# A transformer block on eight cores: the up weights get a semaphore of their own, SyncE issues the transfers of the maxima's rows, and the steps stand in a new order

## The chip, the cores and the metric

The kernel runs on the 8 cores of one Trainium2 chip. Every core computes two of the sixteen sequences, and no data passes between cores. The time is that of one execution in device microseconds, taken on the slowest core; lower is better.

## What is computed

Cross attention with layer norm and rotary positions, then a layer norm, a gated depthwise convolution, a mixture of eight experts of which the two best count, an RMS norm and a small GELU network. The reference, cut to what matters:

```python
# x (16, 256, 256), context (16, 256, 256), 16 query heads of 16, 4 key heads
xn = layernorm(x)
Q, K = rope(xn @ w_q), rope(context @ w_k);  V = context @ w_v
probs = softmax(where(mask, Q @ K.T / 4, min))          # per head
x = x + (probs @ V) @ w_out
x2 = layernorm(x)
x1 = x2 + silu(pw_w @ causal_conv3(x2) + pw_b)
top2 of (x1 @ router_w + router_b) -> rw, softmax over the two, zero elsewhere
moe = sum_e rw[e] * silu(x1 @ expert_w[e] + expert_b[e])
h = rmsnorm(x1 + moe @ out_w + out_b) * norm_w
x = x + h + gelu(h @ down + down_b) @ up + up_b
```

## The kernel before

A core's 512 tokens are four tiles of 128 (`TILES`); tiles 0 and 1 belong to the first sequence, 2 and 3 to the second. Each engine runs one list of instructions in order. The list is made by a table, `AT`: it gives each step a number of beats, and each engine goes through the beats and emits the steps that are due. Only the order within an engine comes from it; across engines, semaphores decide.

SyncE (SP) and ScalarE (ACT) load the inputs by DMA. SP's list is: tokens and context of both sequences, `w_q`, a wait for the small loads of ACT, then `w_late` (840 KB: attention output, pointwise, router, MoE output and down weights), `w_experts` (2 MB), `w_up` (64 KB), biases, small columns and `norm_w`. After them stand only the two moves of `bias_row` and the four stores. `w_late` and `w_up` count on one semaphore, `w_late_in`, and who needs either waits for 32, which is both.

Attention goes tile by tile, and softmax subtracts the maximum of a row inside the matmul:

- TensorE (PE) does `scores`, eight per tile (L1143), and VectorE (DVE) takes each one's `maxima` (L872). `negate` turns them into two terms (L880, L882).
- `max_turn` (L1151) transposes the terms on PE; `max_rows` on ACT copies the result to `max_T` (L618) and issues a DMA (L681) that lays it as extra rows into `q_pair`.
- `scores_T` (L1164), eight per tile in two matmuls each, multiplies keys with these queries, so that the maximum is subtracted already; its first one of a tile waits for that DMA (`m_rows_in`). ACT takes the exponential (`exp_chunk`, L689) into `probs`, and `values` (L1177) multiplies with V. `o_turn`, `att_out` and the rest of the block follow per tile.

The expert weights and the MoE output weights are split on the chip into a high part (ACT, `late_first`, `experts_first`) and a remainder (GpSimd, POOL: `late_rest`, `experts_rest`). The keys of the second sequence are packed by `k_sums` (POOL), `k_first` (ACT), `k_rest` (POOL), `k_turn` (PE), `k_pack0` (ACT) and `k_pack1` (DVE). Many of ACT's copies share the line of one helper, L618, so that tiles tell them apart: `w_hi<-raw` of 512 columns is `late_first`, of 1024 `experts_first`. `keep_warm` puts matmuls on zeros into PE's list.

Of the kernel before, what the change touches and what calls it, by code (L numbers as in the profile page):

```python
# [23 lines left out]
P = 128  # L24
# [3 lines left out]
HID = D // 4  # L28
# [20 lines left out]
WARM_COLS = 256  # L49
FIRST_WARM = 18  # L50

WARM = (8, 9, 3, 2, 2, 5, 2)
MASKED = -float(2.0 ** 100)

# [3 lines left out]
for _name, _size in W_SIZES:  # L59
# [18 lines left out]

AT = {  # L80
    "bias_row": (90, 91),
    "store": (217, 219, 223, 225),
    "centre": (13, 15, 28, 36),
    "q_sum": (24, 29, 52, 64),
    "k_sums": (19, 37),
    "k_rest": (22, 41),
    "root1": (16, 42),
    "wk_permute": (11,),
    "q_rest": (27, 35, 61, 70),
    "key_cast": (14,),  # L90
    "qry_column": (21,),
    "fills": (31,),
    "bias_terms": (90,),
    "late_rest": (53,),
    "experts_rest": (56, 72, 74, 77, 80, 82, 85, 91),
    "root2": (88, 111, 138, 160),
    "route_gap": (115, 134, 162, 186),
    "routing": (135, 163, 181, 187),
    "root3": (173, 194, 213, 215),
    "residual": (179, 216, 218, 219),  # L100
    "ident_first": (85,),
    "wq_permute": (16, 17),
    "x_first": (15, 18, 31, 38),
    "k_first": (21, 39),
    "q_first": (25, 33, 60, 69),
    "k_pack0": (27, 29, 50, 61),
    "q_pack": (30, 32, 40, 52, 65, 72, 74, 75),
    "max_rows": (49, 70, 90, 110),
    "exp_chunk": (
        55, 56, 58, 59, 63, 64, 66, 68, 77, 78, 79, 81, 83, 84, 86, 87, 95, 97, 98, 100, 102, 103, 104, 109,  # L110
        116, 117, 121, 122, 125, 129, 131, 133),
    "o_copy": (73, 92, 113, 139),
    "on_first": (82, 101, 130, 150),
    "z_taps": (93, 118, 140, 165),
    "gate_tanh": (108, 128, 153, 175),
    "u_first": (111, 132, 160, 184),
    "route_tanh": (115, 152, 164, 187),
    "expert_silu": (137, 145, 146, 147, 151, 159, 161, 169, 170, 176, 180, 187, 194, 196, 198, 201),
    "mix_first": (158, 185, 206, 208),
    "square": (173, 193, 212, 214),  # L120
    "h_first": (183, 205, 217, 219),
    "gelu": (211, 214, 220, 221),
    "late_first": (35,),
    "experts_first": (43, 45, 47, 53),
    "ln1_stats": (11, 12, 23, 31),
    "masks": (14,),
    "ln1_scales": (19, 49),
    "key_column": (24,),
    "rope_k_part": (17, 35),
    "k_pack1": (28, 30, 56, 59),  # L130
    "rope_q_part": (20, 26, 50, 62),
    "maxima": (
        33, 37, 38, 40, 41, 42, 44, 45, 48, 52, 53, 55, 58, 61, 64, 66, 70, 72, 74, 76, 77, 80, 82, 83, 89,
        92, 94, 95, 97, 100, 104, 106),
    "negate": (47, 67, 88, 107),
    "normalise": (79, 98, 125, 142),
    "add_stats": (85, 108, 136, 158),
    "apply_norm": (90, 113, 140, 162),
    "conv": (101, 120, 146, 168),
    "silu_residual": (110, 129, 155, 179),  # L140
    "u_rest": (113, 141, 163, 185),
    "top_two": (114, 133, 160, 186),
    "mix": (144, 149, 151, 153, 166, 171, 174, 176, 187, 190, 192, 195, 197, 199, 202, 204),
    "mix_rest": (161, 189, 207, 209),
    "scale_h": (178, 201, 215, 217),
    "result": (216, 218, 219, 223),
    "scale_norm_w": (123,),
    "keep_warm": (14, 22, 35, 39, 42, 52, 61),
    "key_turn": (22,),
    "x_turn": (14, 17, 30, 38),  # L150
    "kv": (15, 32),
    "q_proj": (18, 23, 46, 60),
    "k_turn": (26, 27, 44, 52),
    "q_turn": (28, 29, 37, 50, 64, 64, 72, 74),
    "scores": (
        31, 35, 36, 39, 40, 41, 43, 44, 45, 49, 49, 53, 55, 59, 61, 63, 70, 70, 73, 75, 77, 79, 79, 83, 86,
        91, 93, 94, 96, 99, 99, 102),
    "max_turn": (48, 69, 89, 108),
    "scores_T": (
        54, 55, 56, 58, 62, 63, 65, 66, 75, 76, 78, 80, 82, 83, 85, 86, 95, 96, 97, 98, 101, 101, 104, 107,  # L160
        115, 115, 119, 123, 123, 127, 128, 133),
    "values": (66, 70, 87, 89, 108, 111, 129, 135),
    "o_turn": (77, 93, 124, 141),
    "on_turn": (81, 100, 128, 149),
    "att_out": (83, 102, 133, 155),
    "x2_turn": (92, 114, 142, 166),
    "pointwise": (104, 125, 149, 172),
    "router": (113, 131, 158, 183),
    "experts": (116, 120, 137, 142, 145, 152, 159, 162, 166, 175, 178, 184, 187, 193, 196, 200),
    "mix_turn": (157, 182, 203, 206),  # L170
    "mix_out": (169, 190, 208, 210),
    "h_turn": (181, 204, 216, 218),
    "down": (204, 205, 218, 220),
# [16 lines left out]
def build(nc, a, out):  # L190
# [11 lines left out]
    with ctx:  # L202
# [118 lines left out]
        for i in range(TILES):  # L321
# [19 lines left out]
        names = """x_in0 x_in1 ctx_in0 ctx_in1 key_in tok_in w_kv_in w_q_in rope_q_in rope_k_in w_late_in wx_in bias_in bias_clear small_in  # L341
# [64 lines left out]
        @block.sync  # L406
        def _(sp):
            sp.dma_start(x[:, 0], a["x_tok"][0]).then_inc(S["x_in0"], 16)
            sp.dma_start(ctx_T[:, 0], a["ctx_T"][0]).then_inc(S["ctx_in0"], 16)
            sp.dma_start(raw[:, 0:EARLY], a["w_q"]).then_inc(S["w_q_in"], 16)  # L410
            sp.dma_start(x[:, 1], a["x_tok"][1]).then_inc(S["x_in1"], 16)
            sp.dma_start(ctx_T[:, 1], a["ctx_T"][1]).then_inc(S["ctx_in1"], 16)
            sp.wait_ge(S["key_in"], 16)
            sp.wait_ge(S["tok_in"], 16)
            sp.wait_ge(S["rope_k_in"], 16)
            sp.wait_ge(S["rope_q_in"], 16)
            sp.dma_start(raw[:, EARLY:LATE], a["w_late"]).then_inc(S["w_late_in"], 16)
# [196 lines left out]
        def _(act):  # L614
# [130 lines left out]
            for beat in range(BEATS):  # L745
# [286 lines left out]
        def _(pe):  # L1032
# [355 lines left out]
```

## Time and profile before

| what | us |
|---|---|
| median of 3 runs (118.66 to 120.91) | 118.9 |
| the profiled execution, its own time | 118.06 |
| span of its slowest core, core 5, first to last instruction | 116.3 |
| spans of the eight cores | 110.7 to 116.3 |
| core 5 busy: PE, DVE, ACT, POOL | 105.0, 75.9, 64.5, 50.6 |

All times inside the profile count from the start of the core's span; 1.76 us of the profiled execution lie outside the span of core 5. The profile page shows the slowest core; the other seven can be asked for in the same trace.

### The profile page before, as it was taken

The numbers are of one execution on the slowest core, as the hardware profiler recorded it, in microseconds if no ns is written. First come the engines' busy times: TensorE is split into PE (matmuls) and PEld (weight loads), VectorE is DVE, ScalarE is ACT, GpSimd is POOL, SyncE is SP. The second block draws the span as 40 slices with busy tenths as digits, with TensorE's granted clock in tenths as the row PEclk, the third lists the DMA queues.
The fourth block names the chain that finished last, engine by engine and source line by source line (L and its number), as shares of the span: only waits on it lengthen the run. The fifth ranks groups of instructions, "written<-read, shape, count | busy, mean of one in ns | idle before, by whom it ended". The sixth has DMA issues, their size and how long they took to land.

```text
span 116.3 us, 1923 instructions; the slowest of 8 cores (110.7 to 116.3 us)
## 1 busy us (share of the span) xinstructions
PE 105.0 (90%) x613; PEld 79.5 (68%) x613; DVE 75.9 (65%) x187; ACT 64.5 (55%) x137; POOL 50.6 (43%) x100
## 2 busy tenths in 40 slices
PE   6929889709999999999999999999999999999991
PEld 4728676308778558656948865888879788878660
DVE  5846697823869579778973444697649849764332
ACT  0405274069298978858667568563465252556450
POOL 6967689313282299870031006200351656300660
PEclk9995999985599999999999999999999999999999
DMA  2881398910000000000000000000000000000022
GB/s 49 218 218 56 95 336 293 348 27 0 4 2 0 0 11 6 0 13 1 0 6 6 0 0 0 0 0 0 0 6 3 0 0 0 3 0 0 6 90 90
DMA packets 3258, 5.48 MB, mean 47 GB/s; under 512 B 1264, under 2 KB 2352, under 8 KB 3120
## 3 DMA queue, kind: packets, MB, share of 16 engines
q1 hardware_dynamic: 2384, 5.03, 14.0%
q10 hardware_dynamic: 864, 0.33, 1.2%
q8 instruction: 5, 0.08, 0.3%
q14 instruction: 5, 0.04, 0.1%
HBM read 4.74 MB, written 0.52 MB: 45 GB/s over the span
## 4 chain that ended last, share of the span: by engine, by line
PE 63%; DMA 18%; ACT 7%; DVE 3%; ACTq 2%; POOL 2%; issue 2%; SPq 1%; POOLq 0%
DMA raw<-in_w_up 11%; DMA rope_q<-in_rope_q 7%; PE bank L1164 7%; PE bank L1177 7%; PE bank L1037 6%; PE bank L1039 6%; PE bank L1038 6%; PE bank L1143 5%; PE bank L1043 4%; PE bank L1214 3%; PE bank L1048 3%; PE bank L1198 3%; DVE raw L959 3%; PE bank L1080 2%; PE bank L1118 2%
## 5 line engine op out<-in xcount | busy, mean ns | idle before, releaser
L872 DVE TENSOR_REDUCE mx<-bank 128x2 f32<-128x512 f32 x32 | 21.2, 688 | 8.5 <-PE bank L1143 8.4
L689 ACT ACTIVATE probs<-bank 128x512 f32<-128x512 f32 x32 | 18.1, 597 | 4.2 <-PE bank L1164 3.6
L1037 PE MATMUL bank<-w_hi,q_tok 128*128 128x512 f32 (+1 forms) x40 | 15.5, 387 | 0.0
L959 DVE SCALAR_TENSOR_TENSOR raw<-raw,rw 128x256 f32<-128x256 f32 x28 | 13.6, 484 | 2.3 <-ACT raw L727 1.1
L1038 PE MATMUL bank<-w_lo,q_tok 128*128 128x512 f32 (+1 forms) x40 | 14.9, 372 | 0.0
L1039 PE MATMUL bank<-w_hi,q_tok 128*128 128x512 f32 (+1 forms) x40 | 14.9, 372 | 0.0
L1143 PE MATMUL bank<-kz,q_pair 128*128 128x512 f32 x32 | 14.2, 484 | 0.6 <-DVE mx L872 0.5
L1164 PE MATMUL bank<-q_pair,kz 128*128 128x256 f32 x64 | 13.3, 305 | 0.4 <-ACT probs L689 0.2
L727 ACT ACTIVATE raw<-bank 128x512 f32<-128x512 f32 x16 | 9.4, 601 | 6.5 <-PE bank L1043 4.4
L1164 PEld LDWEIGHTS bank<-q_pair,kz 128*128 128x128 f32 x64 | 10.2, 189 | 2.2 <-ACT probs L689 1.2
L1043 PE MATMUL bank<-bias_rows,ones_b 128*128 128x512 f32 (+3 forms) x28 | 10.5, 375 | 0.0
L508 POOL TENSOR_TENSOR w_lo<-raw,w_hi 128x512 fp32r<-128x512 f32 x8 | 10.0, 1282 | 0.1
L1124 PE MATMUL bank<-warm 128*128 128x256 bf16 x49 | 8.5, 331 | 1.1 <-POOL warm L455 1.1
L451 POOL TENSOR_SCALAR rstd<-mv 128x1 f32<-128x1 f32 (+1 forms) x6 | 1.4, 232 | 17.6 <-DVE mv L903 17.4
L1037 PEld LDWEIGHTS bank<-w_hi,q_tok 128*128 128x128 f32 x40 | 7.5, 189 | 2.1 <-issue 1.0
L1039 PEld LDWEIGHTS bank<-w_hi,q_tok 128*128 128x128 f32 x40 | 7.5, 188 | 1.4
L1177 PE MATMUL bank<-probs,v_aug 128*32 128x512 f32 x64 | 8.3, 603 | 0.0
L1143 PEld LDWEIGHTS bank<-kz,q_pair 128*128 128x128 f32 x32 | 6.1, 207 | 3.3 <-DVE mx L872 2.3
L1038 PEld LDWEIGHTS bank<-w_lo,q_tok 128*128 128x128 f32 x40 | 7.5, 189 | 1.1
L618 ACT ACTIVATE w_hi<-raw 128x1024 fp32r<-128x1024 f32 (+1 forms) x5 | 4.6, 968 | 5.7 <-DMA raw<-in_w_up 5.7
L1124 PEld LDWEIGHTS bank<-warm 128*128 128x128 bf16 x49 | 5.7, 120 | 3.0 <-POOL warm L455 1.1
L452 POOL TENSOR_TENSOR rstd<-rstd,minus_half 128x1 f32<-128x1 f32 (+1 forms) x10 | 6.4, 643 | 0.8
(129 smaller groups left out, 208.3 us busy)
## 6 DMA issues: line engine op xcount, KB each, us to landing
raw<-in_w_experts SPq DMA_DIRECT2D x1, 2048.0 KB, 12.6
raw<-in_w_late SPq DMA_DIRECT2D x1, 840.0 KB, 6.4
x<-in_x_tok SPq DMA_DIRECT2D x2, 256.0 KB, 5.8
ctx_T<-in_ctx_T SPq DMA_DIRECT2D x2, 256.0 KB, 6.7
out_y<-probs SPq DMA_DIRECT2D x4, 128.0 KB, 1.7
raw<-in_w_q SPq DMA_DIRECT2D x1, 256.0 KB, 7.7
w_kv<-in_w_kv ACTq DMA_DIRECT2D x1, 128.0 KB, 4.0
norm_w<-in_norm_w SPq DMA_DIRECT2D x1, 128.0 KB, 10.0
```

Source lines behind the costliest of these rows:

```text
L508: g.tensor_tensor(wx_part(w_lo, c, WX_RESTS), wx_part(raw, c, WX_RESTS), wx_part(w_hi, c, WX_RESTS).bitcast(F32), ALU.subtract).then_inc(S ...
L689: s_.activation(probs[:, kt, grp], ST_BANK[m % 2], ACT.Exp).then_inc(S["exp_ready"], 1)
L872: v.tensor_reduce(mx[:, i].rearrange("p (a y) -> p a y", a=2)[:, :, c], S_BANK[n % 2].rearrange("p (a n) -> p a n", a=2), axis=AX.X, op=AL ...
L959: v.scalar_tensor_tensor(acc[i], ys[n % 4][:, k], weight, acc[i], ALU.mult, ALU.add).then_inc(S["comb_step"], 1)
L1037: t.matmul(dst, l_hi, r_hi, start=start, stop=False)
L1038: t.matmul(dst, l_hi, r_lo, start=False, stop=False)
L1039: return t.matmul(dst, l_lo, r_hi, start=False, stop=stop)
L1043: return t.matmul(dst, ones_b[0:rows, :], bias_rows[0:rows, at:at + n], start=False, stop=True)
L1124: t.matmul(WARM_AT, warm[:, 0:P], warm, start=True, stop=True)
L1143: t.matmul(S_BANK[n % 2], q_pair[:, s, c, q * P:(q + 1) * P], keys_of(s, c % NG), start=True, stop=True).then_inc(S["s_mm"], 1)
L1164: last = t.matmul(ST_BANK[m % 2][:, half * T:(half + 1) * T], kz[:, s, K_SLOTS[grp][half], kt * P:(kt + 1) * P], q_pair[:, s, grp::NG, q * ...
L1177: last = t.matmul(PV_BANK[32 * grp:32 * grp + 32], v_aug[:, s, kt, grp], probs[:, kt, grp], start=(kt == 0), stop=(kt == NT - 1))
```

## The change

`w_up` counts on a new semaphore, `w_up_in`. `late_first` and `att_out` wait for 16 on `w_late_in`, which is `w_late` alone, and `up` waits for `w_up_in`. `max_rows` on ACT becomes `max_copy`, without the DMA; the DMA is issued by SP, behind a wait for the copy. All of `AT` has new numbers, and the matmuls on zeros are dealt out anew (26 before the first real matmul become 32, and the later groups of 9, 3, 2, 2, 5, 2 become 7, 1, 4, 2, 1).

```diff
-WARM = (8, 9, 3, 2, 2, 5, 2)
+WARM = (14, 7, 1, 4, 2, 1)
 AT = {
-    "k_first": (21, 39),
+    "k_first": (23, 48),
...
-            sp.dma_start(raw[0:HID, UP_AT:EXPERTS_AT], a["w_up"]).then_inc(S["w_late_in"], 16)
+            sp.dma_start(raw[0:HID, UP_AT:EXPERTS_AT], a["w_up"]).then_inc(S["w_up_in"], 16)
...
+            def max_rows(i):
+                s, q = seq(i)
+                sp.wait_ge(S["mT_ready"], i + 1)
+                sp.dma_start(q_pair[MAX_ROW::HALF_BLOCK, s, :, q * P:(q + 1) * P].bitcast(F32),
+                             max_T[:, i].bitcast(F32)).then_inc(S["m_rows_in"], 16)
...
             for beat in range(BEATS):
+                for i in due("max_rows", beat):
+                    max_rows(i)
                 for n in due("bias_row", beat):
                     bias_row(n)
...
             def late_first(_):
-                act.wait_ge(S["w_late_in"], 32)
+                act.wait_ge(S["w_late_in"], 16)
...
-            def max_rows(i):
-                s, q = seq(i)
+            def max_copy(i):
                 act.wait_ge(S["mT_mm"], i + 1)
                 copy(max_T[:, i], MT_AT, "mT_ready")
-                act.wait_ge(S["mT_ready"], i + 1)
-                s_.dma_start(q_pair[MAX_ROW::HALF_BLOCK, s, :, q * P:(q + 1) * P].bitcast(F32),
-                             max_T[:, i].bitcast(F32)).then_inc(S["m_rows_in"], 16)
...
             def att_out(i):
-                pe.wait_ge(S["w_late_in"], 32)
+                pe.wait_ge(S["w_late_in"], 16)
...
             def up(i):
+                pe.wait_ge(S["w_up_in"], 16)
                 pe.wait_ge(S["gl_ready"], i + 1)
```

What the new table does is shown at three places, in rows of the engines' lists (line, operation, what it writes and reads; numbered buffers). The lines of the kernel after are 5 to 9 higher.

ScalarE before, from the second packed query half of tile 0 (`q_pair<-bank1`) to the first maxima's rows. `q_tok<-qf1` is `q_first`(1), `k_tok<-kf1` is `k_first`(1), `xT3` the copy of the fourth tile's transposed input.

```order
L618 ACTIVATE q_pair<-bank1 128x4x128
L618 ACTIVATE q_tok<-qf1 128x64x8
L618 ACTIVATE w_hi<-raw 128x512
L618 ACTIVATE xT3<-bank6 128x256
L618 ACTIVATE k_tok<-kf1 128x20x16
L618 ACTIVATE q_pair<-bank7 128x4x128
L618 ACTIVATE w_hi<-raw 128x1024 x3
L618 ACTIVATE max_T<-bank7 32x128
L681 DMA q_pair<-max_T 4x8x128
L618 ACTIVATE kz<-bank5 64x4x128
```

ScalarE after, the same stretch.

```order
L627 ACTIVATE q_pair<-bank1 128x4x128
L627 ACTIVATE w_hi<-raw 128x512
L627 ACTIVATE q_tok<-qf1 128x64x8
L627 ACTIVATE xT2<-bank5 128x256
L627 ACTIVATE xT3<-bank6 128x256
L627 ACTIVATE q_pair<-bank7 128x4x128
L627 ACTIVATE w_hi<-raw 128x1024 x2
L627 ACTIVATE k_tok<-kf1 128x20x16
L627 ACTIVATE q_pair<-bank2 128x4x128
L627 ACTIVATE max_T<-bank7 32x128
L627 ACTIVATE w_hi<-raw 128x1024 x2
L627 ACTIVATE kz<-bank5 64x4x128
```

`late_first` (`w_hi`, 512 columns) stands one place earlier, `xT3` and `q_pack`(2) (`q_pair<-bank7`) now stand ahead of the first `experts_first` (`w_hi`, 1024 columns), and `k_first`(1) behind two of them.

TensorE before, from the seventh score of tile 0 to the first turn of the maxima; `bank5<-ident,k_tok` is `k_turn`(2), the first turn of the second sequence's keys.

```order
L1143 MATMUL bank0<-kz,q_pair 128x512
L1095 MATMUL bank5<-ident,k_tok 128x128 x4
L1143 MATMUL bank1<-kz,q_pair 128x512
L1143 MATMUL bank0<-kz,q_pair 128x512
L1080 MATMUL bank6<-w_qp,xT2 128x256 x2
L1151 MATMUL bank7<-ident,neg_max 32x128
```

TensorE after, from the seventh score to the first `scores_T` (L1169); the twelfth score is the last before `k_turn`(2).

```order
L1148 MATMUL bank0<-kz,q_pair 128x512
L1129 MATMUL bank4<-warm 128x256 x4
L1148 MATMUL bank1<-kz,q_pair 128x512
L1123 MATMUL bank2<-ident,q_tok 128x128 x4
L1129 MATMUL bank4<-warm 128x256 x2
L1148 MATMUL bank0<-kz,q_pair 128x512
L1148 MATMUL bank1<-kz,q_pair 128x512
L1156 MATMUL bank7<-ident,neg_max 32x128
L1085 MATMUL bank6<-w_qp,xT2 128x256 x2
L1148 MATMUL bank0<-kz,q_pair 128x512
L1148 MATMUL bank1<-kz,q_pair 128x512
L1100 MATMUL bank5<-ident,k_tok 128x128 x4
```

The turn of the second sequence's keys moved from ahead of the eighth score to behind the twelfth.

TensorE before at the maxima of tile 3: from their turn (L1151) over the values of tile 2 (L1177), the router of tile 0 and a turn to the first `scores_T` of tile 3 (L1164).

```order
L1151 MATMUL bank7<-ident,neg_max 32x128
L1177 MATMUL bank4<-probs,v_aug 32x512 x8
L1222 MATMUL bank5<-raw,mid0 128x8 x2
L1043 MATMUL bank5<-bias_rows,ones_b 128x8
L1048 MATMUL bank6<-ident,mid1 128x128 x2
L1164 MATMUL bank2<-q_pair,kz 128x256 x2
```

TensorE after, the same stretch.

```order
L1156 MATMUL bank7<-ident,neg_max 32x128
L1203 MATMUL bank6<-raw,mid1 128x256 x2
L1182 MATMUL bank4<-probs,v_aug 32x512 x4
L1227 MATMUL bank5<-raw,mid0 128x8 x2
L1048 MATMUL bank5<-bias_rows,ones_b 128x8
L1169 MATMUL bank2<-q_pair,kz 128x256 x2
```

Between the turn and its use stand one `att_out` (L1203), half of the values and the router, where all the values, the router and a turn stood.

## Rows read from the trace of the kernel before

**Rows 1.** Spans and mean granted TensorE clock of the cores.

```profile
core 3: 115.8 us, clock 0.980
core 4: 110.7 us, clock 1.000
core 5: 116.3 us, clock 0.956
```

**Rows 2.** Chain of waits, core 5, 11 to 26 us: start, us, what.

```profile
11.93 12.35 DMA raw<-in_w_up
```

**Rows 3.** ScalarE, core 5: start, us, operation, tiles, count, idle before and its releaser.

```profile
24.31 0.63 ACT L618 ACTIVATE w_hi<-raw 128x512 fp32r<-128x512 f32 x1 [5.69 <-DMA raw<-in_w_up]
...
25.11 0.46 ACT L618 ACTIVATE k_tok<-kf 128x320 fp32r<-128x320 f32 x1
25.47 0.59 ACT L618 ACTIVATE q_pair<-bank 128x512 fp32r<-128x512 f32 x1
25.94 2.95 ACT L618 ACTIVATE w_hi<-raw 128x1024 fp32r<-128x1024 f32 x3
30.23 0.27 ACT L618 ACTIVATE max_T<-bank 32x128 fp32r<-32x128 f32 x1 [1.34 <-PE bank L1151]
30.53 0.96 ACTq L681 DMA_DIRECT2D q_pair<-max_T  x1
```

**Rows 4.** TensorE, core 5: the turn of the second sequence's keys.

```profile
26.31 1.11 PE L1095 MATMUL bank<-ident,k_tok 128*128 128x128 f32 x4 [2.99 <-POOL k_tok L571]
```

**Rows 5.** TensorE, first L1164 of cores 3, 4 and 5, in this order.

```profile
32.44 0.47 PE L1164 MATMUL bank<-q_pair,kz 128*128 128x256 f32 x2 [0.45 <-ACT q_pair L618]
27.53 0.47 PE L1164 MATMUL bank<-q_pair,kz 128*128 128x256 f32 x2 [0.39 <-ACT q_pair L618]
33.14 0.40 PE L1164 MATMUL bank<-q_pair,kz 128*128 128x256 f32 x2
```

**Rows 6.** Stretches of core 5: length, busy (count) per engine, PE clock, DMA share, GB/s.

```profile
26.30:32.50 6.20, 6.19 (x23) 4.94 (x24) 3.78 (x9) 3.76 (x6) 2.20 (x4) 0.53 0.01 3
32.50:100.00 67.50, 67.10 (x414) 51.11 (x412) 47.74 (x124) 44.45 (x98) 27.12 (x55) 1.00 0.01 2
```

**Rows 7.** SP's issues, core 5: start, us of the issue.

```profile
11.09 0.33 SPq L417 DMA_DIRECT2D raw<-in_w_late  x1
11.46 0.43 SPq L418 DMA_DIRECT2D raw<-in_w_experts  x1
```

**Rows 8.** The DMA table of core 5: KB each, us from issue to landing.

```profile
raw<-in_w_experts SPq DMA_DIRECT2D x1, 2048.0 KB, 12.6
raw<-in_w_late SPq DMA_DIRECT2D x1, 840.0 KB, 6.4
...
bias_rows<-bias_t SPq DMA_DIRECT2D x2, 11.5 KB, 2.4
```

**Rows 9.** VectorE, core 5: the first three maxima of tile 0.

```profile
17.77 0.69 DVE L872 TENSOR_REDUCE mx<-bank 128x2 f32<-128x512 f32 x1
...
19.69 1.28 DVE L872 TENSOR_REDUCE mx<-bank 128x2 f32<-128x512 f32 x2
```

**Rows 10.** Around the maxima of tile 3, core 5, TensorE and ScalarE.

```profile
55.91 1.02 PE L1198 MATMUL bank<-raw,mid 128*128 128x256 f32 x4
...
58.37 0.27 PE L1151 MATMUL bank<-ident,neg_max 128*32 128x128 f32 x1
58.57 1.93 PE L1177 MATMUL bank<-probs,v_aug 128*32 128x512 f32 x16
...
61.33 0.72 PE L1164 MATMUL bank<-q_pair,kz 128*128 128x256 f32 x4
...
59.06 0.25 ACT L618 ACTIVATE max_T<-bank 32x128 fp32r<-32x128 f32 x1
59.34 0.53 ACTq L681 DMA_DIRECT2D q_pair<-max_T  x1
```

**Rows 11.** A stretch of core 0, columns as in Rows 6.

```profile
23.00:26.00 3.00, 1.06 (x7) 0.97 (x8) 0.33 (x2) 3.00 (x6) 1.46 (x3) 1.00 0.00 0
```

More of the change, by code:

```diff
@@ L80 @@
 AT = {
[L81 to L103, printed above, removed]
-    "k_first": (21, 39),
[L105 to L108, printed above, removed]
-    "exp_chunk": (
-        55, 56, 58, 59, 63, 64, 66, 68, 77, 78, 79, 81, 83, 84, 86, 87, 95, 97, 98, 100, 102, 103, 104, 109,
-        116, 117, 121, 122, 125, 129, 131, 133),
@@ L112 @@
[L112 to L131, printed above, removed]
-    "maxima": (
[L133 to L154, printed above, removed]
+    "max_rows": (51, 72, 87, 110),
+    "bias_row": (73, 88),
+    "store": (216, 219, 224, 225),
+    "centre": (13, 14, 30, 34),
+    "q_sum": (25, 31, 55, 66),
+    "k_sums": (20, 42),
+    "k_rest": (24, 49),
+    "root1": (18, 35),
+    "wk_permute": (15,),
+    "q_rest": (28, 37, 59, 69),
+    "key_cast": (16,),
+    "qry_column": (17,),
@@ new lines @@
+    "fills": (95,),
+    "bias_terms": (67,),
+    "late_rest": (126,),
+    "experts_rest": (50, 53, 61, 63, 71, 74, 76, 99),
+    "root2": (93, 114, 139, 158),
+    "route_gap": (116, 141, 176, 190),
+    "routing": (123, 160, 176, 191),
+    "root3": (174, 196, 208, 215),
+    "residual": (199, 210, 212, 218),
+    "ident_first": (88,),
+    "wq_permute": (17, 18),
+    "x_first": (19, 20, 37, 37),
+    "k_first": (23, 48),
+    "q_first": (27, 35, 58, 68),
+    "k_pack0": (29, 30, 55, 59),
@@ new lines @@
+    "q_pack": (32, 33, 42, 49, 64, 69, 74, 75),
+    "max_copy": (50, 72, 87, 110),
+    "exp_chunk": (
+        56, 60, 62, 63, 65, 67, 70, 72, 79, 80, 82, 83, 85, 87, 89, 90, 92, 94, 97, 98, 102, 103, 106, 107,
+        115, 122, 124, 125, 129, 130, 131, 133),
+    "o_copy": (78, 96, 113, 140),
+    "on_first": (84, 105, 126, 150),
+    "z_taps": (100, 117, 143, 168),
+    "gate_tanh": (109, 128, 158, 179),
+    "u_first": (110, 142, 160, 180),
+    "route_tanh": (123, 147, 176, 191),
+    "expert_silu": (137, 138, 141, 148, 159, 163, 164, 165, 174, 176, 184, 191, 195, 197, 202, 203),
@@ new lines @@
+    "mix_first": (162, 183, 201, 209),
+    "square": (173, 194, 208, 214),
+    "h_first": (194, 206, 217, 219),
+    "gelu": (213, 213, 220, 221),
+    "late_first": (34,),
+    "experts_first": (44, 46, 51, 53),
+    "ln1_stats": (11, 12, 24, 33),
+    "masks": (16,),
+    "ln1_scales": (21, 40),
+    "key_column": (26,),
+    "rope_k_part": (19, 40),
+    "k_pack1": (30, 31, 57, 59),
+    "rope_q_part": (22, 27, 52, 63),
+    "maxima": (
+        34, 36, 37, 38, 42, 44, 45, 47, 49, 50, 54, 56, 60, 62, 65, 67, 70, 72, 73, 75, 76, 78, 80, 83, 85,
+        87, 89, 94, 96, 98, 101, 105),
@@ new lines @@
+    "negate": (48, 69, 84, 107),
+    "normalise": (81, 99, 120, 147),
+    "add_stats": (91, 112, 137, 156),
+    "apply_norm": (95, 117, 141, 161),
+    "conv": (102, 122, 150, 170),
+    "silu_residual": (110, 129, 159, 180),
+    "u_rest": (114, 143, 165, 184),
+    "top_two": (115, 136, 173, 190),
+    "mix": (139, 144, 148, 153, 164, 166, 174, 176, 182, 185, 188, 191, 197, 200, 203, 205),
+    "mix_rest": (163, 187, 202, 210),
+    "scale_h": (178, 199, 211, 217),
+    "result": (212, 218, 219, 223),
@@ L155 @@
+    "scale_norm_w": (116,),
+    "keep_warm": (16, 25, 33, 45, 47, 64),
+    "key_turn": (18,),
+    "x_turn": (16, 19, 32, 35),
+    "kv": (16, 38),
+    "q_proj": (20, 22, 50, 59),
+    "k_turn": (27, 29, 53, 54),
+    "q_turn": (30, 31, 41, 46, 63, 67, 73, 73),
     "scores": (
-        31, 35, 36, 39, 40, 41, 43, 44, 45, 49, 49, 53, 55, 59, 61, 63, 70, 70, 73, 75, 77, 79, 79, 83, 86,
-        91, 93, 94, 96, 99, 99, 102),
-    "max_turn": (48, 69, 89, 108),
+        33, 34, 36, 37, 40, 41, 44, 45, 47, 48, 52, 52, 56, 57, 65, 66, 67, 71, 71, 74, 75, 77, 79, 80, 83,
+        85, 89, 93, 95, 97, 100, 104),
@@ L159 @@
+    "max_turn": (49, 70, 86, 108),
     "scores_T": (
[L160 to L173, printed above, removed]
+        55, 58, 61, 62, 64, 65, 67, 72, 78, 79, 81, 82, 84, 85, 88, 89, 91, 92, 96, 96, 99, 100, 104, 105,
+        114, 120, 120, 124, 128, 128, 131, 132),
+    "values": (68, 75, 89, 93, 102, 111, 129, 135),
+    "o_turn": (79, 97, 119, 145),
+    "on_turn": (83, 101, 125, 149),
+    "att_out": (86, 109, 132, 153),
+    "x2_turn": (98, 118, 144, 163),
@@ L174 @@
+    "pointwise": (105, 125, 155, 176),
+    "router": (113, 134, 162, 184),
+    "experts": (115, 121, 137, 141, 146, 149, 157, 163, 166, 172, 178, 184, 187, 193, 196, 201),
+    "mix_turn": (161, 183, 200, 207),
+    "mix_out": (170, 190, 205, 211),
+    "h_turn": (182, 204, 216, 218),
+    "down": (208, 210, 218, 220),
     "up": (213, 215, 221, 222),
@@ L339, in build @@
         LAST_BANK = [bank[(7, 4)[i % 2]] for i in range(TILES)]
-        names = """x_in0 x_in1 ctx_in0 ctx_in1 key_in tok_in w_kv_in w_q_in rope_q_in rope_k_in w_late_in wx_in bias_in bias_clear small_in
+        names = """x_in0 x_in1 ctx_in0 ctx_in1 key_in tok_in w_kv_in w_q_in rope_q_in rope_k_in w_late_in w_up_in wx_in bias_in bias_clear small_in
             id_ready va_ones half_ready ones_ready warm_ready kt_filled qt_filled kz_clear wk_perm wq_perm z_zero w_hi_ready w_lo_ready wx_hi_ready wx_lo_ready ident_cast norm_ready
@@ L759, in _ @@
                     q_pack(n)
-                for i in due("max_rows", beat):
-                    max_rows(i)
+                for i in due("max_copy", beat):
+                    max_copy(i)
                 for m in due("exp_chunk", beat):
```

## The prediction, made before the changed kernel ran

> **What bounds the kernel now.** I read the cores first, then the chain of waits, then the stretch that the chain names, and last the rest of the span.
>
> The eight cores run the same program, and yet their spans differ by 5.6 us: core 4 needs 110.7, core 5 116.3 [rows 1]. The metric takes the slowest, so what core 4 doesn't lose is what can be won. The chain of core 5 names it: one piece is a DMA of 12.35 us, the up weights, that lands at 11.93 + 12.35 = 24.28 [rows 2]. They are needed at the very end of the block; but ScalarE's `late_first` waits for both loads of `w_late_in`, stands still for 5.69 us and starts at 24.31 [rows 3]. Behind it in ScalarE's list is `k_first`(1), at 25.11, and TensorE stands 2.99 us until the turn of those keys at 26.31 [rows 4], ahead of the eighth score of tile 0. So the maxima of tile 0 are late, their copy starts at 30.23, its DMA is issued at 30.53 [rows 3], and the first `scores_T` runs at 33.14 [rows 5].
>
> From there on everything takes equally long on every core: 116.3 - 33.14 = 83.16 on core 5, 110.7 - 27.53 = 83.17 on core 4, 115.8 - 32.44 = 83.36 on core 3 [rows 1, 5]. The reason is TensorE: between 32.5 and 100 it is busy for 67.10 of 67.50 us at full clock [rows 6]. The span is the time of the first `scores_T` and 83.2 more. The change is judged by that one instant on the slowest core, and by whether the new order keeps the 83.2.
>
> **The wait for the up weights.** With the new semaphore `late_first` needs `w_late` alone, which lands at 11.09 + 6.4 = 17.49 [rows 7, 8], before ScalarE used to come to it: the 5.69 us at that place are gone. But the next wait is near. Two `experts_first` now stand ahead of `k_first`(1), of the fourth packed query half and of the copy of the maxima, and they need `w_experts`, which lands at 11.46 + 12.6 = 24.06 [rows 7, 8], only 0.22 us before the up weights did. ScalarE will stand still again, five rows further down. What is won is not the wait; it is that less stands between its end and the copy of the maxima.
>
> Before, copy and landing are 30.23 - 24.28 = 5.95 us apart, with the keys' turn, the eighth score, its maximum and the query projection in between. After, all eight scores of tile 0, and four of tile 1, stand ahead of the keys' turn. VectorE has the eighth maximum early: in the trace before the first starts at 17.77 and the second, behind a rope step, at 19.69; seven at 1.28 / 2 = 0.64 end at 24.2 [rows 9], which is no later than 24.06 by anything that matters, since ScalarE still has 2.8 us of rows ahead of the copy. These are two `experts_first` (2 x 2.95 / 3 = 1.97), `k_first`(1) (25.47 - 25.11 = 0.36) and a `q_pack` (25.94 - 25.47 = 0.47) [rows 3]. The copy starts at 24.06 + 2.80 = 26.86 instead of 30.23: **3.37 us** earlier. The keys' turn comes 1.20 us after `k_first`(1), as before (26.31 - 25.11) [rows 3, 4], at 24.06 + 1.97 + 1.20 = 27.2; its two groups cost TensorE 1.11 each at the most and are done by 29.4, in time for the rows of maxima.
>
> **The DMA on SP.** From the copy's start to the first `scores_T` core 5 took 33.14 - 30.23 = 2.91 us [rows 3, 5]; for tile 3 it was 61.33 - 59.06 = 2.27 [rows 10], with TensorE's other work inside, so the trip is no longer than that. SP has no row for this transfer. Its nearest is `bias_rows`, the same kind of move inside the core's memory: 2.4 from issue to landing [rows 8], which with the 0.25 us of the copy is 2.65. I take 2.7, between 2.27 and 2.91. First `scores_T` at 26.86 + 2.70 = 29.56: **3.58 us** earlier in all. ScalarE no longer issues (0.96 us here, 0.53 at tile 3 [rows 3, 10]); that is counted at nothing, because behind the first `scores_T` ScalarE has 44.45 us of work in 67.5 [rows 6]. On SP the issues stand between the moves of the biases and ahead of the stores, and SP has nothing else to do there.
>
> **The rest in a new order.** The same 12 scores, four query turns, four key turns and three query projections lie ahead of the first `scores_T` in both lists, so the same work remains. A new order can hardly gain on TensorE, idle for 0.40 us in 67.5 [rows 6], but it can lose. One place looks worse: the maxima of tile 3. From their turn to their use TensorE had 61.33 - 58.37 = 2.96 us of work. Now half of the values is missing (1.93 / 2 = 0.97) and a turn, and an `att_out` is new (at most 1.02) [rows 10]: 2.6 to 2.9 remain. The trip needs 59.06 - 58.37 = 0.69 to the copy and 2.27 to 2.7 behind it, so 3.0 to 3.4. TensorE stands for 0.1 to 0.8; I take 0.5. The matmuls on zeros stay as good as equal in number (49 before, 47 after; 47 and 46 of them ahead of the first `scores_T`, where TensorE has gaps). `att_out` and `up` wait for loads that landed by 24.3, so these edits cost nothing; they would cost a wait only if used before that.
>
> **The sum**, against the profiled execution of 118.06 us: 118.06 - 3.58 + 0.50 = **115.0**. The median of the runs stands 0.84 higher, at 118.9. On that scale the forecast is **115.8**, 2.6% less. With the short trip (2.27) and no stall at tile 3 it would be 114.9, with the long one (2.91) and 0.8 there 116.3.
>
> **Rival 1: the clock.** On core 5 TensorE ran at half clock, 1.2 GHz, after it had waited for the keys: 0.53 granted from 26.3 to 32.5, with 6.19 of 6.20 us busy [rows 6]. After the change TensorE still waits for `w_experts`: between its twelfth score (about 25.8, two maxima behind the negation) and 29.56 it has only the two key turns. If the clock falls there, the half-clock stretch reaches beyond the first `scores_T`, where nothing hides it: half of such a stretch, 3.1 us, costs 1.55, all of it 3.1. That gives 117.4, and 118.9 at worst. Against it: core 0 was busy for 1.06 of 3.00 us and kept 1.00 [rows 11]. The Trainium skill ("TensorE: Matmul & The Clock Gate", section "HAM oscillation — how this bites in real kernels") says that a wait for a DMA between groups of matmuls makes the next group start cold; by that rule this rival would be the forecast. Core 5's 0.53 agrees with it, core 0's 1.00 does not.
>
> **Rival 2: the wait only changes its name.** If something that I place ahead of the wait slips behind it (the query turn of tile 1, say), the copy keeps its 5.95 us and only the 0.22 us between the two landings are won: 118.7. The order speaks against it, since every row that makes the maxima of tile 0 stands ahead of the wait.
>
> **Rival 3, slower than before: the trip by SP.** Each of the four tiles' rows of maxima has a `scores_T` in line behind it, and the spare time is used up already at tiles 0 and 3. If the trip takes longer on SP, every tile pays. The 3.1 us of the forecast are gone when each is 0.8 longer, 3.5 us instead of 2.7; at 1.5 longer it is 115.8 + 6.0 = 121.8. For it: SP's queue carries all the large loads. Against it: `bias_rows` lands in 2.4 by the same queue, and after 26.3 the queues move 3 GB/s, so nothing lies ahead [rows 6, 8]. No row here shows a small transfer behind a large one.
>
> **How the numbers follow.** Two per cent, about what a measurement of this kernel can tell from no change, is 2.4 us: faster means below 116.5. The forecast (114.9 to 116.3) has 0.62 and lies nearly whole in faster; rival 1 (116.6 to 118.9) has 0.25, most of it within 2%; rival 2 has 0.06, within; rival 3 has 0.07, most of it slower. Together: faster 0.62, same 0.33, slower 0.05. The range reaches from 114.0 (the forecast's lower end, less some of the gaps that the old order left at the end of the span) to 118.0, which takes in two thirds of rival 1.
>
> **What the profile after would show.** ScalarE: `late_first` without a wait near 18, then an idle stretch ended by `raw<-in_w_experts` near 24 on core 5. The copy of the maxima near 26.9 and SP's issue right behind it. First `scores_T` near 29.6 on the slowest core, and span less that instant still 83 to 84 on all cores. The spread of the cores stays, since the landing of `w_experts` sets it as that of the up weights did. The prediction is wrong if the first `scores_T` is not some 5.5 us behind the landing of `w_experts`, if the rest is over 84.5, or if the clock row shows half clock behind the first `scores_T`.

## The result, and the profile after

The kernel after takes **114.71 us** (median of 4 runs, 114.21 to 114.83), the kernel before, on the same chip, 119.51 (118.66 to 120.91). The ratio is 0.961, with a 95% interval of 0.953 to 0.970: faster by 3.9%. Executions that fell in a slower state of the chip are left out of every ratio, and of the medians in the section on the experiments. Forecast were 115.8, with a range of 114.0 to 118.0. The profiled execution took 114.83; the forecast on its scale was 115.0. The sum came out close, but partly by luck: three of its numbers were off, two too high and one too low, and the misses nearly cancel. The runs below show which.

Spans and clocks of the cores after:

```profile
core 2: 109.4 us, clock 1.000
core 3: 113.0 us, clock 1.000
...
core 6: 113.0 us, clock 0.985
core 7: 109.4 us, clock 1.000
```

The spread is 3.6 us now, against 5.6 before [rows 1]. The chain of waits of core 6, the slowest (start, us, what):

```profile
11.30 13.62 DMA raw<-in_w_experts
...
25.90 1.04 ACT w_hi L627
26.95 0.36 ACT k_tok L627
27.30 0.48 ACT q_pair L627
...
27.96 1.92 DMA q_pair<-max_T
29.93 0.80 PE bank L1169 x2
```

The expert weights, landing at 11.30 + 13.62 = 24.92, stand where the up weights stood [rows 2]. Behind them come two conversions (the row is the second's), the keys, the queries, the copy of the maxima, its DMA and the first `scores_T`. ScalarE of the same core, to compare with [rows 3] (start, us, operation, tiles, count, idle before and its releaser):

```profile
17.28 0.64 ACT L627 ACTIVATE w_hi<-raw 128x512 fp32r<-128x512 f32 x1
...
24.94 2.00 ACT L627 ACTIVATE w_hi<-raw 128x1024 fp32r<-128x1024 f32 x2 [3.33 <-DMA raw<-in_w_experts]
...
27.69 0.25 ACT L627 ACTIVATE max_T<-bank 32x128 fp32r<-32x128 f32 x1
27.84 1.99 ACT L627 ACTIVATE w_hi<-raw 128x1024 fp32r<-128x1024 f32 x2
29.74 0.57 ACT L627 ACTIVATE kz<-bank 64x512 fp32r<-64x512 f32 x1
```

`late_first` waits for nothing any more. ScalarE stands at `experts_first`, and the copy comes 27.69 - 24.92 = 2.77 us after the landing, where it was 5.95. TensorE around the first `scores_T`, on core 6 and then on core 2, against [rows 4, 5]:

```profile
28.05 1.09 PE L1100 MATMUL bank<-ident,k_tok 128*128 128x128 f32 x8 [2.13 <-POOL k_tok L580]
29.93 0.80 PE L1169 MATMUL bank<-q_pair,kz 128*128 128x256 f32 x2 [0.78 <-DMA q_pair<-max_T]
```

```profile
26.72 0.63 PE L1100 MATMUL bank<-ident,k_tok 128*128 128x128 f32 x4 [0.37 <-DVE rq L870]
27.11 0.48 PE L1169 MATMUL bank<-q_pair,kz 128*128 128x256 f32 x2
```

Core 6 waits for the rows of maxima, and by the chain for the landing. Core 2, where the same weights land at 20.92, starts at 27.11 without a wait, and the key turn right ahead waits 0.37 us for VectorE, not for the landing. That is the floor of this order, 2.8 us ahead of core 6.

The stretches behind it (length, busy and count per engine, granted clock of TensorE, DMA share, GB/s), first core 6, then core 2, against [rows 6]:

```profile
29.90:33.00 3.10, 3.07 (x11) 2.67 (x11) 1.50 (x3) 2.48 (x5) 2.19 (x4) 0.54 0.00 0
33.00:36.00 3.00, 3.00 (x22) 2.48 (x21) 1.88 (x4) 2.42 (x5) 3.00 (x4) 1.00 0.00 0
```

```profile
27.10:36.00 8.90, 8.82 (x58) 6.42 (x56) 7.65 (x15) 7.49 (x17) 7.21 (x10) 1.00 0.01 2
```

Core 6 runs the first 3.1 us behind its gap at half clock (1.2 of 2.4 GHz). Its rest, span less first `scores_T`, is 83.07; core 2's is 109.4 - 27.11 = 82.29. Before, it was 83.2 at full clock [rows 1, 5].

### The profile page after: what moved, and what is told of

Its sections match the earlier page's. It is cut to its first block, busy times and chain, and to the rows that moved or that the text cites. A ratio compares the mean times of both kernels' runs of the same rounds, so it can differ in the third digit from the quotient of the medians.

```text
span 113.0 us, 1923 instructions; the slowest of 8 cores (109.4 to 113.0 us)
## 1 busy us (share of the span) xinstructions
PE 101.4 (90%) x611; PEld 77.2 (68%) x611; DVE 76.2 (67%) x187; ACT 63.7 (56%) x137; POOL 49.7 (44%) x100
## 4 chain that ended last, share of the span: by engine, by line
PE 68%; DMA 21%; ACT 3%; DVE 2%; issue 2%; ACTq 2%; POOL 1%; SPq 0%; DVEq 0%
DMA raw<-in_w_experts 12%; PE bank L1169 8%; PE bank L1042 8%; DMA rope_q<-in_rope_q 7%; PE bank L1044 7%; PE bank L1043 7%; PE bank L1182 7%; PE bank L1148 5%; PE bank L1048 4%; PE bank L1053 3%; PE bank L1219 3%; PE bank L1203 3%; PE bank L1272 2%; DMA q_pair<-max_T 2%; PE bank L1123 2%
## 5 line engine op out<-in xcount | busy, mean ns | idle before, releaser
L1148 PE MATMUL bank<-kz,q_pair 128*128 128x512 f32 x32 | 14.1, 468 | 0.5 <-DVE mx L877 0.5
L1169 PE MATMUL bank<-q_pair,kz 128*128 128x256 f32 x64 | 13.3, 311 | 0.8 <-DMA q_pair<-max_T 0.8
L1169 PEld LDWEIGHTS bank<-q_pair,kz 128*128 128x128 f32 x64 | 10.7, 197 | 3.9 <-DMA q_pair<-max_T 1.9
```

The source lines that it names most:

```text
L1148: t.matmul(S_BANK[n % 2], q_pair[:, s, c, q * P:(q + 1) * P], keys_of(s, c % NG), start=True, stop=True).then_inc(S["s_mm"], 1)
L1169: last = t.matmul(ST_BANK[m % 2][:, half * T:(half + 1) * T], kz[:, s, K_SLOTS[grp][half], kt * P:(kt + 1) * P], q_pair[:, s, grp::NG, q * ...
```

## The experiments

In what follows L is the landing of the expert weights, F the first `scores_T`, the trip is F less the start of the maxima's copy, and the rest is the span less F. A late core is one where the landing L holds up the copy; on an early core it doesn't. Each ratio is to the kernel before on the same chip, and times are medians.

**The semaphore alone**, on the kernel before:

```diff
-            sp.dma_start(raw[0:HID, UP_AT:EXPERTS_AT], a["w_up"]).then_inc(S["w_late_in"], 16)
+            sp.dma_start(raw[0:HID, UP_AT:EXPERTS_AT], a["w_up"]).then_inc(S["w_up_in"], 16)
# and the three waits as after; everything else as before
```

Expected: 

> The kernel before with the new semaphore alone (old order, ACT issues). Theory (span = first scores_T + 83.2, and the first scores_T = landing of w_experts + what ACT's list has between it and the copy of the maxima + the trip): late_first runs near 18 without a wait, the keys' turn is no longer late, and three experts_first (2.95 us) stand between the landing and the copy, so copy = landing + 2.95 and first scores_T = landing + 5.7, against landing + 8 to 9 before on the late cores. Time about 115.5 to 116.0, 3% below before, some 1 us above the kernel after. Rival (the new order made the gain, the semaphore only allows it): within 1% of before.

Measured: 115.91 (115.50 to 116.57, 4 executions), ratio 0.981 (0.976 to 0.986). That is the theory's time, and about half of what the whole change gains. The distances are the theory's too: on the late cores the copy stands 2.85 to 2.9 behind L, and the rest is 83.2 to 83.5 on the six cores that kept full clock (84.65 and 84.95 on the two that didn't). Its profiled execution took 117.93, so only such distances are used of it. What it teaches more is in ScalarE's list of core 2, and in the first `scores_T` below it (the last row, TensorE):

```profile
29.50 0.25 ACT L618 ACTIVATE max_T<-bank 32x128 fp32r<-32x128 f32 x1
29.78 1.10 ACTq L681 DMA_DIRECT2D q_pair<-max_T  x1
30.98 0.59 ACT L618 ACTIVATE kz<-bank 64x512 fp32r<-64x512 f32 x1 [1.23 <-issue]
31.48 0.58 ACT L618 ACTIVATE q_pair<-bank 128x512 fp32r<-128x512 f32 x1
...
32.20 0.48 PE L1164 MATMUL bank<-q_pair,kz 128*128 128x256 f32 x2 [2.65 <-ACT q_pair L618]
```

The issue takes 1.10 us of ScalarE, and `scores_T` waits for a query copy (`q_pair<-bank`) that stands behind it, not for the DMA. The trip of the old order, 2.7 here, is ScalarE's queue. [Rows 5] said so on cores 3 and 4.

**SyncE's issue alone**, on the kernel before (`max_rows` split into a copy on ACT and a DMA on SP; old semaphore, old order).

Expected: 

> The kernel before with the issue on SP alone (old semaphore, old order). Theory: the wait for the up weights and all behind it stay, the trip from copy to first scores_T shrinks from 2.7 to 2.9 us to about 2.2; time 0.3 to 0.7 us below before, which is inside 1%. Rival (freeing ACT of the issues is what shortens the part behind the first scores_T from 83.2 to 82.3): that part becomes 82.3, time 1.2 to 1.5 us below before.

Measured: 117.92 (117.19 to 118.88), ratio 0.998 (0.994 to 1.003): no difference that stands out. The trip falls to 2.24 to 2.34 on six cores (2.6 on the other two), the rest stays at 82.95 to 83.4, and the copy remains 4.7 to 6.3 behind L. So the rival, a rest of 82.3, didn't come.

**Both, in the old order.**

Expected: 

> The kernel before with the semaphore and the issue on SP, in the old order. Theory: first scores_T = landing of w_experts + 5.2, rest 83.2 as in the old order: 0.5 us less than with the semaphore alone, and about 0.8 us more than the kernel after, which has 0.2 us less ahead and 0.9 us less behind. Rival (the new order is needed): well above the kernel after, by 2 us or more.

Measured: 115.54, from two executions only (115.36 and 115.72), too few for a ratio; the kernel before had 118.2 on this chip. That is near the theory's time, and not the rival's. On the late cores the copy is 2.85 to 2.88 behind L, the trip 2.22 to 2.27, the rest 82.9 to 83.4, and 84.24 on core 4, which has half clock behind F. Now TensorE waits for the DMA (core 4):

```profile
29.56 0.50 PE L1168 MATMUL bank<-q_pair,kz 128*128 128x256 f32 x2 [1.83 <-DMA q_pair<-max_T]
```

**The new order with the old wait**: the kernel after, but `late_first` and `att_out` wait for the up weights as well.

```diff
             def late_first(_):
                 act.wait_ge(S["w_late_in"], 16)
+                act.wait_ge(S["w_up_in"], 16)
```

Expected: 

> The kernel after, but late_first and att_out wait for the up weights too, as before. Theory: ACT stands at late_first until the up weights land (about 24.3 on the late cores); behind it now stand q_first(1), xT2, xT3 and a q_pack, on which the query turn and four scores of tile 0 depend, so the copy of the maxima is some 6 us behind the landing and the first scores_T 8 us or more: time within 1.5% of before, perhaps above it. Rival (the new order made the gain): close to the kernel after, 114.7 to 115.5.

Measured: 120.32, ratio 1.019 (1.006 to 1.032): 1.9% above the kernel before. ScalarE and TensorE of core 5:

```profile
24.34 0.63 ACT L627 ACTIVATE w_hi<-raw 128x512 fp32r<-128x512 f32 x1 [6.45 <-DMA raw<-in_w_up]
...
33.40 0.27 ACT L627 ACTIVATE max_T<-bank 32x128 fp32r<-32x128 f32 x1 [0.69 <-PE bank L1157]
...
26.01 2.05 PE L1065 MATMUL bank<-w_kv,ctx_T 128*128 128x128 f32 x8 [6.01 <-ACT xT L627]
```

In the new order both last `xT` copies stand behind `late_first`, and TensorE, with scores of tile 0 further down its list, stands 6.01 us for them. So a wait there costs more than it did, and more than the expectation had: the copy is 8.3 to 9.7 behind L, where the kernel before has 4.7 to 6.4 and some 6 were expected. The rest is 82.3 to 82.4 on all eight cores. So the new order needs the semaphore.

**After, with ScalarE issuing again**: the semaphore and the new order without SyncE's part.

```diff
             def max_copy(i):
+                s, q = seq(i)
                 act.wait_ge(S["mT_mm"], i + 1)
                 copy(max_T[:, i], MT_AT, "mT_ready")
+                act.wait_ge(S["mT_ready"], i + 1)
+                s_.dma_start(q_pair[MAX_ROW::HALF_BLOCK, s, :, q * P:(q + 1) * P].bitcast(F32),
+                             max_T[:, i].bitcast(F32)).then_inc(S["m_rows_in"], 16)
```

Expected: 

> The kernel after, with the transfers of the maxima's rows issued by ScalarE again, everything else as after. Theory (SyncE's issue shortens only the trip from the copy of the maxima to the first scores_T): the trip goes from the 2.20 to 2.24 us of the trace after back to about 2.7, the rest behind the first scores_T stays near 82.3 at full clock, the time is some 0.5 us above the kernel after, about 115.2. Rival (ScalarE's relief is what shortens the rest): the rest returns to 83.2 and the time is 116 or more. Second rival (the issue doesn't matter at all in this order): trip 2.2 and 114.7.

Measured: 115.40 (114.94 to 116.12), ratio 0.972 (0.964 to 0.980). The time is near the theory's 115.2, but the theory fell on both of its distances: the trip is 2.20 to 2.25 on the late cores, as with SyncE, and the rest is 83.3 to 83.8, as the first rival had it. To compare it with the kernel after on one chip, both ran again.

Expected of it: 

> The kernel after with the transfers of the maxima's rows issued by ScalarE, again, beside the kernel after on one chip. Theory (in the new order the 0.96 us of each issue on ScalarE stand between the maxima and the conversions, key columns and exponentials behind them): trip 2.2, rest 83.3 to 83.8 against 82.3, time 1.0 us above the kernel after. Rival (the difference between the two was one of chips): both within 0.3 us.

Expected of the kernel after: 

> The kernel after once more, unchanged, on the same chip as the others of this call: 114.7, rest 82.3 at full clock and up to 83.2 with half clock behind the first scores_T.

Measured: 115.93 with ScalarE's issue (0.982, 0.975 to 0.988) and 114.21 without (0.967, 0.962 to 0.973); the two intervals don't meet. The cause, in ScalarE's rows of an early core each, first with ScalarE's issue (core 0 of its first run), then the kernel after (core 2):

```profile
24.52 0.27 ACT L619 ACTIVATE max_T<-bank 32x128 fp32r<-32x128 f32 x1 [0.18 <-PE bank L1152]
24.82 1.10 ACTq L682 DMA_DIRECT2D q_pair<-max_T  x1
25.97 2.01 ACT L619 ACTIVATE w_hi<-raw 128x1024 fp32r<-128x1024 f32 x2 [1.18 <-issue]
27.88 0.57 ACT L619 ACTIVATE kz<-bank 64x512 fp32r<-64x512 f32 x1
28.35 0.58 ACT L690 ACTIVATE probs<-bank 128x512 f32<-128x512 f32 x1
```

```profile
24.53 0.27 ACT L627 ACTIVATE max_T<-bank 32x128 fp32r<-32x128 f32 x1 [0.19 <-PE bank L1156]
24.70 1.99 ACT L627 ACTIVATE w_hi<-raw 128x1024 fp32r<-128x1024 f32 x2
26.59 0.57 ACT L627 ACTIVATE kz<-bank 64x512 fp32r<-64x512 f32 x1
27.63 0.60 ACT L694 ACTIVATE probs<-bank 128x512 f32<-128x512 f32 x1 [0.46 <-PE bank L1169]
```

F is 27.10 and 27.11. With the issue everything behind the copy comes 1.3 us later, the exponentials start 0.72 later, and TensorE waits for them; without it ScalarE waits for TensorE. TensorE's waits of the first kernel behind F (us in total, times, longest) name them; in the kernel after this row is missing:

```profile
PE bank L1165 <- ACT probs L690: 0.8, 2, 0.5
```

Rest 83.4 against 82.29: ScalarE's issue is worth 1.1 us there, and these waits are 0.8 of it. The Trainium skill ("DMA: Bandwidth & Descriptors", section "Issuing engines are not separate DMA queues") says that issuing from another engine saves only the sequencer's time for the issue, and that this is usually small beside the DMA itself. The traces agree that the DMA itself gains nothing, as the trip is 2.2 by either engine in this order. They don't agree that the issue is small: it took 0.96 to 1.10 us beside the 1.92 of the DMA, on a queue that was full.

**After, with the conversions behind the copy of the maxima**:

```diff
-    "experts_first": (44, 46, 51, 53),
+    "experts_first": (50, 56, 60, 66),
```

Expected: 

> The kernel after, with the four ScalarE steps experts_first put at beats 50, 56, 60 and 66 instead of 44, 46, 51 and 53, so that the first of them stands behind the copy of the maxima and nothing that leads to the first scores_T stands behind the landing of the experts' weights. Theory (on the late cores that landing, 24.5 to 25.5 us, sets the first scores_T through ScalarE's queue): the first scores_T comes at 27.1 to 27.6 on all cores, as on the early cores of the trace after, the spread of the spans goes, they are 109.5 to 110.5, and the time is 111 to 112. Rival (the experts' weights are waited for elsewhere on the way, or ScalarE's conversions run late into the scores): the first scores_T is early but idle time of 1 to 3 us shows behind it, and the time is 113.5 to 115.

Measured: 114.34 (114.28 to 114.67), ratio 0.963 (0.957 to 0.969). F is 27.1 on five cores although L is up to 24.68 there: the landing sets F only through ScalarE's queue. But the rest is 84.0, the rival's side. TensorE of core 2:

```profile
30.82 0.51 PE L1169 MATMUL bank<-q_pair,kz 128*128 128x256 f32 x2 [0.84 <-ACT probs L694]
...
32.25 0.51 PE L1169 MATMUL bank<-q_pair,kz 128*128 128x256 f32 x2 [0.38 <-ACT probs L694]
```

Three conversions of 1.05 us now stand between exponentials, and TensorE waits for the exponentials. It is the same lesson as ScalarE's issue: 1 us in this place is paid.

**After, with 14 more matmuls on zeros in the gap** ahead of the key turns:

```diff
-WARM = (14, 7, 1, 4, 2, 1)
+WARM = (14, 7, 1, 4, 2, 1, 14)
-    "keep_warm": (16, 25, 33, 45, 47, 64),
+    "keep_warm": (16, 25, 33, 45, 47, 64, 53),
```

Expected: 

> The kernel after, with 14 more of TensorE's matmuls on zeros put into its gap ahead of the first scores_T. Theory (the half clock behind the first scores_T on cores 0, 4 and 6 follows from the gap): the granted clock is 1.00 behind the first scores_T on the late cores too, the rest is 82.3 on all cores, and the slowest core gains 0.3 to 0.7 us, time 114.0 to 114.4. Rival (the half clock has nothing to do with the gap): some late cores still show it, rest 82.8 to 83.2 there, time 114.7 as after; a cost of the extra matmuls would show as a later first scores_T, up to 0.5 us.

Measured: 114.72 (113.53 to 114.85), ratio 0.962 (0.951 to 0.973), as after. The stretch of 3 us behind F, on core 2 of this kernel and on core 2 of the kernel after run again:

```profile
30.10:33.10 3.00, 2.30 (x12) 1.90 (x12) 2.17 (x5) 2.64 (x6) 2.11 (x4) 1.00 0.00 0
```

```profile
29.80:32.80 3.00, 2.95 (x9) 2.58 (x10) 1.52 (x3) 2.49 (x5) 2.10 (x4) 0.50 0.00 0
```

With the gap filled the clock is 1.00 there on all eight cores and the rest 82.1 to 82.6. That fits the theory but is one execution with four late cores, and unfilled gaps don't always cost the clock. In the four traces of this order with the gap left open (both of the kernel after, both with ScalarE's issue), TensorE waited 1.60 to 2.46 us ahead of the key turns on the six cores that show half clock behind F; four other cores waited 1.75 to 2.48 us and kept 1.00, and no core that waited less lost it. So a wait goes before every half clock here, but doesn't always bring one. The time doesn't fall: the extra matmuls put F of the early cores back by 1.0, which costs nothing, and the slowest core is the one with the latest landing (25.43), which would gain some half a microsecond by it.

**After, with the conversions where ScalarE has room**:

```diff
-    "experts_rest": (50, 53, 61, 63, 71, 74, 76, 99),
+    "experts_rest": (57, 61, 63, 71, 78, 78, 99, 99),
-    "late_first": (34,),
-    "experts_first": (44, 46, 51, 53),
+    "late_first": (40,),
+    "experts_first": (51, 52, 77, 91),
```

Expected: 

> The kernel after, with ScalarE's four experts_first at beats 51, 52, 77 and 91 (the first two right behind the copy of tile 0's maxima, the others in idle places of ScalarE at 36.5 and 43.4 us), GpSimd's experts_rest behind them at 57, 61, 63, 71, 78, 78, 99 and 99, and late_first at 40 instead of 34. Theory (the first scores_T of the late cores hangs on the landing of the experts' weights only through ScalarE's queue, and the rest grows only where conversions crowd ScalarE right behind the first scores_T): first scores_T at 27.1 to 27.3 on all cores, rest 82.3 to 82.8, spans 109.4 to 110.2, time 111.2 to 112.0. Rival (the conversions cost their time wherever they stand behind the first scores_T): rest 83.5 to 84, spans near 111, time 113 to 114.5.

Measured: **112.89** (112.87 to 113.19), ratio 0.956 (0.952 to 0.960), against 114.21 of the kernel after on the same chip. F is 27.1 on seven cores with landings from 20.3 to 24.5, the rest 82.5 to 82.7: the theory's. The time is 0.9 above the upper end of what it gave, because one core is late from the beginning (in each of the six executions at least one core takes 111.1 or more):

```profile
core 0: 109.7 us, clock 1.000
...
core 7: 111.1 us, clock 0.985
```

Its F is 28.55. The stretch from 9 to 13 us of cores 7 and 0:

```profile
9.00:13.00 4.00, 3.70 (x18) 3.45 (x19) 1.97 (x7) 0.47 (x2) 2.71 (x8) 0.57 0.15 51
```

```profile
9.00:13.00 4.00, 3.70 (x28) 3.36 (x29) 2.70 (x10) 1.46 (x4) 2.98 (x9) 1.00 0.54 158
```

Core 7 does 18 matmuls there at half clock, core 0 does 28 at full. Ahead of it TensorE waits twice, on core 0 from 6.4 to 8.0 us and again for 0.86. Core 7 waits less: 0.89 and 0.86 us, the shortest first wait of the eight cores, since its matmuls on zeros at the start took the longest (4.37 us for 24, against 3.62 on core 0). So the length of the wait doesn't pick the late core. The kernel before shows it on cores 2, 5 and 6 (0.62 to 0.67 granted), the kernel after on core 5 (0.57).

**The same, with ten more matmuls on zeros at the start**:

```diff
-WARM = (14, 7, 1, 4, 2, 1)
+WARM = (24, 7, 1, 4, 2, 1)
```

Expected: 

> The kernel of the casts moved aside, with ten more of TensorE's matmuls on zeros in its gap from 6.4 to 8.0 us. Theory (the one core per execution that is 1.4 us late there, at half clock from 9 to 13 us, is late because of that gap): 1.00 granted from 9 to 13 us on all cores, spans 109.6 to 109.8 on all, time 111.3 to 111.6. Rival (the half clock at 9 to 13 us doesn't hang on the gap, or the matmuls push back what follows): one core still at 111, time 112.9 or more.

Measured: **111.57** (111.53 to 112.21), ratio 0.941 (0.937 to 0.946), as expected. In the profiled execution the clock from 9 to 13 us is 1.00 on all cores, and all spans lie between 109.6 and 109.7:

```profile
core 5: 109.6 us, clock 1.000
core 6: 109.7 us, clock 0.999
core 7: 109.6 us, clock 1.000
```

Core 6 had its weights at 25.12 and core 7 at 18.99; their spans are 0.1 apart. In two of the six executions, at 112.2, two cores took 110.3 to 110.4. That the ten matmuls take the late core away is shown. That the length of the gap had made it late is not: core 7 still waits 0.85 and 0.86 us here, much as core 7 did without them, and keeps 1.00. This is the best version, 2.1 to 2.7% below the kernel after by the ratios to the kernel before.

## Why the prediction was right, and where it was wrong

**The wait and its successor: right.** The 5.69 us at `late_first` went, ScalarE stood again at `experts_first`, and the copy came 2.77 us behind the landing on all five cores that the landing bounds, where 2.80 was forecast. The semaphore alone gave 2.85 to 2.9, so the new order's share in this term is 0.1. That a spread of the cores stays (3.6 us), and why, was right too.

**The trip: mis-sized, 2.2 instead of 2.7.** I took the 2.91 us of core 5 as an upper end for a DMA. The rows of cores 3 and 4 in the same group named the releaser, ScalarE's query copy [rows 5], and I read only the times. What the DMA needs is 0.27 from copy to issue and 1.92 to its landing, where I set 2.4 from `bias_rows` [rows 8]. Nor is the short trip SyncE's doing in the new order, where ScalarE's issue gives 2.2 as well.

**ScalarE's issue at nothing: wrong.** The step rested on ScalarE's 44.45 us of work in 67.5 [rows 6]. That is an average; in the 4 us behind the copy ScalarE is full, by the order that puts two conversions there. Kept on ScalarE, the issue makes the rest 83.3 to 83.8 instead of 82.3.

**The rest in the new order: wrong in sign**, 82.3 at full clock instead of 83.2 + 0.5. The 0.9 is neither the order's nor the issue's alone: old order with SyncE 82.95 to 83.4, new order with ScalarE 83.3 to 83.8, both 82.3. Why the old order keeps its 83 with SyncE stays open. It is hardly a wait: behind F TensorE's waits add up to 0.8 us there (core 1) and 0.7 in the kernel after (core 2), but its busy time is 79.64 against 78.87 us, for 482 and 483 matmuls. The stall at tile 3 didn't come. TensorE and, last but one, ScalarE on core 6, with SyncE's issue at the end, against [rows 10]:

```profile
55.05 0.27 PE L1156 MATMUL bank<-ident,neg_max 128*32 128x128 f32 x1
55.16 1.03 PE L1203 MATMUL bank<-raw,mid 128*128 128x256 f32 x4
...
57.69 0.49 PE L1169 MATMUL bank<-q_pair,kz 128*128 128x256 f32 x2
...
55.53 0.25 ACT L627 ACTIVATE max_T<-bank 32x128 fp32r<-32x128 f32 x1
...
55.80 0.54 SPq L428 DMA_DIRECT2D q_pair<-max_T  x1
```

The cover is 57.69 - 55.05 = 2.64, inside the 2.6 to 2.9 that I had. The need was over-counted: the copy comes 0.48 behind the turn, not 0.69, and the `scores_T` 2.16 behind the copy without a wait.

**The sum.** Behind the landing I had 2.80 + 2.70 + 83.7 = 89.2; core 6 shows 113.0 - 24.92 = 88.1. The landing was taken as 24.06, from core 5 before; on the slowest core after it was 24.92. Minus 1.1 and plus 0.9 make the 0.2 by which the span missed; that they nearly cancel is luck. The landing differs from core to core and from run to run (19.0 to 26.6 in the profiles here), and I treated one core's value as the kernel's. The median, forecast as 115.8, was missed by 1.1: before, it stood 0.84 above the profiled execution, and after, 0.1 below it.

**Rival 1, the clock, happened in part**, and with it one of the prediction's own signs of being wrong: half clock reaches beyond F on cores 0, 4 and 6. There the rest is 83.18, 82.81 and 83.07, against 82.55 on core 3, which waited for the rows of maxima too and kept full clock: 0.3 to 0.6 us each, less than my 1.55 to 3.1. At full clock TensorE would be busy for 2.30 of those 3 us, so half clock lost little more than the idle time. The rule of the Trainium skill ("TensorE: Matmul & The Clock Gate", section "HAM oscillation — how this bites in real kernels"), a cold start behind a wait, is borne out by cores 0, 4 and 6 and not by core 3, which waited 2.48 us ahead of its key turns and kept 1.00. **Rivals 2 and 3 didn't happen**: the copy is 2.8 behind the landing, and the trip by SyncE is 1.92 from issue to landing, with no large load in the queue then. The prediction found no row of a small transfer behind a large one, but [rows 2] is one: the 64 KB of up weights, issued behind 2 MB on the same queue, took 12.35 us.

## What to carry to other kernels

A wait that is removed is worth what stands between the next wait and the end of the chain: look for the next landing, and count the work that the list puts behind it. What an engine does for a microsecond is priced in the few microseconds where it stands, not by the engine's share of the span: the same conversions lengthened the rest by 1.7 us between the exponentials of tile 0, and by 0.2 with two of the four behind the copy and two in places where ScalarE idled. Where the slowest of eight cores counts, take off the path whatever varies between cores (a landing, a clock that falls behind a gap); with both gone, the eight spans of the profiled execution lay within 0.1 us.

## What the runs showed of the hardware that was not expected

The same 2 MB load takes from 10.2 us (core 7) to 14.1 us (core 3) from issue to landing in one execution of the kernel after, and which cores are late changes from run to run:

```profile
raw<-in_w_experts SPq DMA_DIRECT2D x1, 2048.0 KB, 14.1
```

```profile
raw<-in_w_experts SPq DMA_DIRECT2D x1, 2048.0 KB, 10.2
```

The first issue of the maxima's rows takes 0.96 to 1.10 us of ScalarE, or 0.66 to 0.68 of SyncE; the issues for tiles 2 and 3 take 0.53 to 0.60 of either. After gaps of like length TensorE's clock fell on some cores and not on others: behind 2.04 us it was 0.50 on core 2 of the kernel after run again, behind 2.48 us it was 1.00 on core 3 of the kernel after.
